# Tile building: a group's tile transfers move behind the next group's casts, and group bounds are loaded one group ahead

### What is the reference?

```
x = _layernorm(x + _L0_gnn_ref(x, edge_index, W1, W2))                 # graph convolution, twice
x = _layernorm(x + _L1_gnn_ref(x, edge_index, edge_attr, ...))         # attention over edges
x = _layernorm(x + _L2_gnn_ref(x, src, dst, edge_weight, ...))         # gated, weighted sums both ways
x = _layernorm(x + _L3_gnn_ref(x, edge_index, ...))                    # convolution and decoder

out  = segment_sum(msgs, dst)                    # msgs = h[src] * norm
a_in  = segment_sum(feat_in[src] * iw[:, None], dst, num_segments=N)
a_out = segment_sum(feat_out[dst] * ow[:, None], src, num_segments=N)
```

### What does the change do?

ScalarE's two transfers leave `evacuate` and become `store`. `store` of a group is called one group later, between the casts up to the first unit of the group after it and that group's evacuation; the last group of a loop turn (ten groups) and the very last group are stored at once. In ScalarE's and in TensorE's program the bound of the group after next is loaded within a step (ScalarE: after the casts, before `store`; TensorE: after the products); at the start of each turn of the loop two bounds are loaded.

```diff
             def some(i, n):
-                u0 = bound(2 * HALF * i)
+                u0, u1 = bound(2 * HALF * i), bound(2 * HALF * i + 1)
                 for m in range(n):
-                    u1 = bound(2 * HALF * i + m + 1)
-                    step(2 * HALF * i + m, m, i, u0, u1)
-                    u0 = u1
+                    b = 2 * HALF * i + m
+                    last = isinstance(b, int) and b == NB * HALF - 1
+                    u0, u1 = u1, step(b, m, i, u0, u1, lambda: None if last else bound(b + 2) if m + 1 < n else None)
...
                     nc.scalar.copy(T[:, h, :, :], ps[...]).then_inc(moved, 1)
+
+                def store(b, n, i):
+                    h, d, q = n % 2, b // HALF if isinstance(b, int) else 2 * i + n // HALF, n % HALF
                     act.wait_ge(moved, b + 1 + 2)
                     act.dma_start(k["counts"][...], T[:, h, 0:HALF, :]...).then_inc(stored[h], 16)
...
-                def step(b, n, i, u0, u1):
+                def step(b, n, i, u0, u1, following):
                     last = isinstance(b, int) and b == NB * HALF - 1
                     with act.Fori(u0 + 1, u1 if last else u1 + 1) as u:
                         widen(u)
+                    u2 = following()
+                    if n > 0:
+                        store(b - 1, n - 1, i)
                     evacuate(b, n, i, u1)
+                    if n == 2 * HALF - 1 or last:
+                        store(b, n, i)
+                    return u2
...
-                def step(b, n, i, u0, u1):
+                def step(b, n, i, u0, u1, following):      # TensorE
                     h = n % 2
...
                         ins.then_inc(summed_out, 1)
+
+                    return following()
```

### What does the profiler show before the change?

The page is one execution under the profiler, slowest core; times in us unless marked ns, Lnnn a source line. Parts: engine busy times, 40 slices in busy tenths (PEclk is TensorE's granted clock), DMA queues, the critical chain, the costliest instruction groups (busy, mean ns, idle before and its releaser), DMA issues. The chain is left out here.

```text
span 4501.7 us, 86999 instructions
## 1 busy us (share of the span) xinstructions
PE 3416.6 (76%) x18418; PEld 2487.3 (55%) x18419; DVE 2742.0 (61%) x9353; ACT 1723.4 (38%) x5554; POOL 1120.1 (25%) x882
## 2 busy tenths in 40 slices
PE   5555557888887775998864334798998699998988
PEld 4333336777776674675643223777887344544444
DVE  7899999998987775324358886877765300000523
ACT  1455542333434443201148875877764000000110
POOL 1788888888884000010000000000000000000000
PEclk9999999999988887999975555999999899999989
DMA  3444433556666665475656553533321253542074
GB/s 102 106 112 112 112 91 104 141 172 195 202 187 206 230 230 197 138 212 151 173 162 192 178 168 109 168 124 123 110 95 47 94 192 106 194 151 58 0 268 134
DMA packets 437185, 657.95 MB, mean 146 GB/s; under 512 B 98332, under 2 KB 293367, under 8 KB 436962
## 3 DMA queue, kind: packets, MB, share of 16 engines
q1 hardware_dynamic: 354306, 526.63, 37.1%
q10 hardware_dynamic: 53040, 121.95, 7.4%
q0 software_dynamic: 29744, 8.16, 2.6%
HBM read 439.64 MB, written 216.02 MB: 146 GB/s over the span
## 5 line engine op out<-in xcount | busy, mean ns | idle before, releaser
L996 POOL DMA_INDIRECT slots<-all_B,put_index x800 | 1052.1, 1315 | 342.9 <-issue 239.5
L1831 POOL DMA_DIRECT2D out_dram<-all_B x7 | 8.6, 1227 | 2181.2 <-DVE all_B L1815 2181.2
L972 PE MATMUL put_ps<-put_right_in,put_left_in 128*128 128x125 f32 x2380 | 368.3, 308 | 159.0 <-ACT put_left_in L840 139.7
L770 DVE TENSOR_SCALAR put_hot<-all_iota_bf,put_words_in 128x125 bf16<-128x125 bf16 x2400 | 441.5, 307 | 3.3 <-DMA put_words_in<-slots 3.3
L972 PEld LDWEIGHTS put_ps<-put_right_in,put_left_in 128*128 128x128 f32 x2380 | 322.7, 213 | 186.5 <-ACT put_left_in L840 156.8
L840 ACT CAST put_left_in<-put_hot 128x640 f32 (+1 forms) x238 | 172.5, 725 | 654.7 <-issue 422.4
L2366 DVE TENSOR_TENSOR upd_pre<-upd_po,upd_bias 125x512 f32<-125x512 f32 x25 | 17.3, 692 | 622.0 <-PE upd_po L2297 622.0
L1242 ACT ACTIVATE lm_raised<-lm_hot,srt_words 128x125 f32<-128x125 bf16 x1200 | 360.4, 385 | 86.8 <-DVE lm_top L1157 64.1
L1277 PE MATMUL lm_ps<-lm_v,lm_node 125*128 x1220 | 170.0, 184 | 274.9 <-DVEq L1144 100.7
L1941 PE MATMUL att_ps<-att_right,att_left 128*125 128x125 f32 x2380 | 319.6, 287 | 67.1 <-ACT att_right L1962 53.0
L976 PE MATMUL put_ps<-put_right_out,put_left_out 128*128 128x125 f32 x2380 | 360.1, 306 | 3.7 <-DVE put_right_out L778 1.8
(11 more groups left out here) (381 smaller groups left out, 5766.7 us busy)
## 6 DMA issues: line engine op xcount, KB each, us to landing
c_T<-counts SPq DMA_DIRECT2D x255, 312.5 KB, 3.3
pair<-put_T ACTq DMA_DIRECT2D x125, 625.0 KB
hot<-put_hot SPq DMA_DIRECT2D x480, 160.0 KB
att_ring<-hot SPq DMA_DIRECT2D x240, 320.0 KB, 3.1
gio_T<-pair SPq DMA_DIRECT2D x60, 1250.0 KB, 5.9
all_A<-in_edge_attr_dram SPq DMA_DIRECT2D x100, 448.0 KB
lm_planes<-src_rows SPq DMA_DIRECT2D x123, 320.0 KB, 3.7
counts<-put_T ACTq DMA_DIRECT2D x125, 312.5 KB
```

The source lines that it names most:

```text
L770: ins = v.tensor_scalar(hot[:, h, t, c * S:c * S + P], k["iota_bf"][:, :], words_in[:, j, c, t:t + 1], None, ALU.is_equal)
L972: ins = t_.matmul(tile(1, c), left_in[:, c, :], right_in[:, c, :], start=False, stop=False, skip_group_check=True)
L996: nc.gpsimd.indirect_dma_start(slots, bass.IndirectOffsetOnAxis(index[:, C * g + j:C * g + j + 1], 0), stage[:, C * g + j, :], None).then_ ...
```

### How fast was the old version?

| | us |
|---|---|
| median of 3 runs (lowest, highest) | 4492.32 (4491.47, 4492.35) |
| the profiled execution's own time | 4503.69 |
| its span in the profile | 4501.7 |
| TensorE (PE) busy | 3416.6 (76%) |
| VectorE (DVE) busy | 2742.0 (61%) |
| ScalarE (ACT) busy | 1723.4 (38%) |
| GpSimd (POOL) busy | 1120.1 (25%) |
| ScalarE casts of the tile building (L840), first and last start | 692.1 and 1753.6 |
| evacuation copies (L852), 125 of 1.72 to 1.73 each, first and last start | 721.3 and 1757.0 |

### What was predicted before the run?

The prediction took VectorE's 168.5 us of idle time in the 1068 us tile building as the most to regain; 15 us in the first half plus 75 in the second made 90 off, 4402 us, with 8 chances in 10 for 4365 to 4460.

### Did it help?

Run time went down by 1.5%.

| | us | ratio to the kernel before, 95% interval |
|---|---|---|
| kernel before, median of 8 | 4488.62 (4471.62 to 4493.29) | |
| changed kernel, median of 8 | 4421.02 (4409.65 to 4435.43) | 0.9854 [0.9835, 0.9872] |
| profiled execution of the changed kernel | 4416.42, span 4414.6 | |

The kernel is 1.5% faster, some 68 us. In the two traces all the difference but some 5 us lies in the tile building. It ran from the first cast's start at 692.1 to the last evacuation copy's start at 1757.0 before, and runs from 685.1 to 1668.4 now: 1064.9 and 983.3 us, 81.6 us less. From that copy to the end it is 2744.7 and 2746.2 us.

What follows compares the result with a forecast made beforehand.

Steps and rivals of the forecast that it cites:

- The place: Tile building, 1068 us: at most VectorE's idle 168.5 us can return, mostly in the second half, waiting on ScalarE's cast.
- The round: ScalarE's time per group of one unit in tile building: from 4.88 to some 4.0 us, 0.9 less.
- The sum: Tile building: about 15 us off in the first half, 75 in the second, 90 in all, giving 4402 us.
- 1.8 us by the gap: ScalarE between copy and next cast: bound's load and DMA starts, put at 1.8 us, now follow the cast.
- the change takes all three out of this gap: ScalarE's 2.35 us from copy's end to next cast loses the wait for its copy, two DMA starts, the bound's load.
- The early load: ScalarE's load of the bound moves behind the cast, partly overlapping cast and small copy (0.9 us); no size of its own.
- The clock: TensorE's slow stretches in tile building (granted clock 0.81) could limit the gain, or ease with fewer pauses; no time given.
- The way to a loss: Evacuations start about 1 us later, ScalarE stays at 4.9 us, TensorE held 0.2 us a group: 4517 us; slower: 0.04.

### Why was the prediction right, and what it left without a price?

The main cause of the gain: before, ScalarE's sequencer had to wait for the end of its own 1.73 us copy, since the transfers' starts behind the copy need its data; all that stood behind that wait, two starts (0.9 us) and the load of the next bound with its register work (about 1.3 us, of which the load itself is 0.6), ran after the copy with the engine idle, in every group. With the transfers started a group later nothing holds the sequencer there, and the load runs under the copy. The proof is the pair of kernels that differ in that wait alone: with the transfers late and the loads left in their old place they took 16 us less than the kernel before when the wait was kept, and 78 us less without it (ratios 0.9967 and 0.9823). The changed kernel had 0.9842 in that set. In the traces the load starts 0.1 us behind the copy's end with the wait, and 0.05 us behind the copy's start without it.

- The place was right. The forecast said that VectorE's idle time in the tile building, 168.5 us, was all that could come back, that most lay in the second half, and that it hung on ScalarE's round. In the trace after VectorE's idle time is 80.2 us less, and the tile building 81.6 us shorter; the rest of the program kept its time.
- The round was right in size. Forecast: from 4.88 to some 4.0 us, about VectorE's own time for a unit. Measured over 52 rounds of groups of one unit: median 4.92 before and 3.93 now.
- The sum (15 us in the first half, 75 in the second, 90 in all, 4402 us) was somewhat high; the medians lie 68 us apart, at 4421 us. In the two traces the first half gave some 9 us (VectorE's busy time from 692 to 1240 us went from 504.4 to 513.2) and the second the rest of the 81.6, near 73. The rest of the difference is mostly the trace the sum was read from, an execution 15 us above the median of its kernel. That the 75 us came out so near is in part luck: they were to come from 92.5 us of waits for TensorE's products, of which 57.8 went; most of the rest came from waits for which the trace names nobody, 16.5 us before and 0.9 now.
- One reading of the rows was off: the load and the starts were put at "1.8 us by the gap". The gap of 2.35 us less the 0.16 us between copy and first start leaves 2.19. The total of the round doesn't use it.
- The step "the change takes all three out of this gap" (the wait for the copy, the starts, the load) held: the gap is gone in the trace. What the forecast didn't see is that the three are not side by side. It gave the wait no price of its own; the rows show 0.16 us for it, and it was worth most of the gain, because of what it kept behind it. The early load, which the forecast counts as a part of the cure, isn't one. Placed early, alone, it brought 15 us: it went from behind the copy to between cast and evacuation, where it delayed the evacuation (1.98 us from cast to copy in place of 0.80). The transfers late, alone, brought 94 and 78 us in two sets; in the set in which both were run that is 8 us more than the whole change, a difference within the uncertainty.
- The clock, which the forecast left open in both directions, rose in the second half from 0.84 to 0.94. It isn't what shortened ScalarE's round: with eight added products on zeros a unit filling TensorE's pause the kernel before reached 0.99 over the same groups, and its round stayed at 4.91 us in the median; it took 68 us longer in all, by what it lost in the first half. But over these groups it was 33 us faster than before, where the change gave 71. So a part of the gain, up to some 25 us, may have come by way of the clock that the shorter pauses raised; how much stays open.
- The way to a loss, evacuations that start later and hold TensorE up, did happen in part: over the groups of one unit the copy starts 2.22 us after the cast in place of 0.80 (median), and TensorE's wait for it at the start of a group (L191) rose from nothing listed to 11.3 us, some 0.1 us a group where 0.2 was feared. ScalarE's round didn't stay at 4.9, so it didn't eat up the gain.
- What the change left: at the end of most of the 12 turns of ten groups VectorE still stands idle for 2.4 to 4.0 us, while ScalarE starts two transfers and loads two bounds. With 20 groups in a turn the time was no clearly different one (0.9812 beside 0.9842 to 0.9854): half of these pauses went, and behind each jump back of the longer loop ScalarE's sequencer stood still for 3.87 to 6.34 us, which took the same time again.

### What carries over to other kernels?

Ask of every wait on an engine's own result not how long it lasts but what the sequencer could have done meanwhile: register loads, DMA starts and the dispatch of the next instructions all stand behind it. The cure is to issue the dependent DMA one step later, when its data are long there; moving the register loads early is no cure, unless they land under work of the engine's data path that is longer than they are. Look the sequencer's own instructions up in the trace by their line (`--source`): the timeline leaves them out, and here they showed the load's place and the stand behind the jump outright. And try the parts of such a change one by one: here the one part was worth all of it.

### What did the runs show of the hardware?

- A register load from SBUF on ScalarE's sequencer took 0.27 to 0.99 us in the second half of the tile building; with its register work and the loop's entry it is some 1.3 us of bare time (from the end of the second start at 1656.30 to the cast at 1657.60), and nothing when it stands behind a 1.73 us copy that needn't be waited for (0.03 us between copy and cast). The Trainium skill ("Perfetto Trace Analysis", DVE / Act Engine Instruction) says that the sequencer is ready for its next instruction as soon as the one before is pushed into the wait queue, and under DMA Instruction — HWDGE that a DMA's semaphore wait is the sequencer's own. The trace agrees with both: in the kernel before the load starts behind the DMA starts, 1.15 us after the copy's end; without a wait there it starts 0.05 us after the copy's start.
- DMA starts overlap ScalarE's own work in the same way: the start at 1579.10 lies 0.59 us behind the start of a 0.73 us cast.
- Behind a taken branch back over the longer loop body (20 groups) ScalarE's sequencer stood still for 3.87 to 6.34 us, five times of five; over the body of ten groups the next instruction came after 0.22 to 0.26 us, eleven times of eleven.
- Added products on zeros raised the granted clock from 0.84 to 0.99 over the groups with pauses, but over the groups without them the clock of that kernel was 0.87, where the kernel before had 0.94. Why it fell there stays open.
